# Score exponentials and edge gates kept in PSUM, with the stages in another order

### What does this kernel compute?

```python
# layer 0: attention on the graph
A = jnp.tanh((x @ q) @ (x @ k).T / sqrt(128) / 8.0) * 8.0
A = jnp.exp(A) * adj
out = A / A.sum(-1, keepdims=True) @ x @ v
# layer 1: gated edges
x_h = elu(x @ Wi + bi)
e = sigmoid(a_tgt[:, :, None] + a_src[:, None, :] + be) * mask
agg, self_part = e @ x_h, x_h * e.sum(-1, keepdims=True)
out = concat([elu(concat([agg, self_part]) @ Wn + bn), x_h]) @ Wm + bm
# layer 2: Chebyshev filter with the graph's Laplacian, relu
# layer 3: five gated steps
for _ in range(5):
    m = adj @ h; av = concat([m, m]); u3 = h @ u3_w.T + u3_b
    z, r = sigmoid(av @ w3_w.T + w3_b + u3), sigmoid(av @ w4_w.T + w4_b + u3)
    h = (1 - z) * h + z * tanh(av @ w5_w.T + w5_b + (r * h) @ u5_w.T + u5_b)
```

### What does the change do?

The exponentials of score tiles 2 and 3 go to the slot's `psA` and `psB` rather than back into `E`, and VectorE's product with the adjacency reads them there and writes `E`. The gates of edge tiles 0 and 3 go to `psA`; VectorE reads them there. Both use the same bank, so that ScalarE waits, ahead of gate 3, until VectorE has read gate 0. The four lists of stages are new throughout, with the same stages in them; a few constants made in the first round are tied to VectorE's stages in the order in which they stand. Of the new order only VectorE's and ScalarE's stretch through layers 0 and 1 is shown, before and after; elsewhere it differs in the same manner, in the gated steps too.

```diff
 "scalar", query to self
-query.1 scores01.0 query.2 x0.3 scores01.1 scores23.0 norm3.0- query.3 scores01.2 scores23.1 norm3.1- scores23.2
-norm3.2- scores01.3 scores23.3 norm0.0 norm3.3- x1.0 norm0.1 x1.1 xh.0 norm0.2 xh.1 gates.0 x1.2 edges.0 gates.1 norm0.3
-xh.2 x1.3 edges.1 sums1.0 xh.3 gates.2 edges.2 gates.3 self.0 sums1.1 edges.3 sums1.2 self.1 sums1.3 self.2 self.3
+query.1 scores01.0 x0.2 scores23.0 scores01.1 scores23.1 x0.3 query.2 norm3.0- query.3 norm3.1- scores01.2 scores23.2
+scores01.3 norm3.2- scores23.3 norm0.0 norm3.3- x1.0 norm0.1 x1.1 xh.0 norm0.2 xh.1 gates.0 x1.2 edges.0 gates.1 xh.2
+norm0.3 edges.1 sums1.0 x1.3 gates.2 xh.3 edges.2 sums1.1 gates.3 self.0 edges.3 sums1.2 self.1 sums1.3 self.2 self.3
 "vector", x1 to out1
-sums0.2 spread0.2 x1.0 sums0.3 x1.1 xh.0 spread0.3 xh.1 x1.2 edges.0 xh.2 x1.3 edges.1 xh.3 sums1.0 edges.2 self.0
-sums1.1 edges.3 out1.0 spread1.0 sums1.2 self.1 self.2 sums1.3 out1.1 spread1.1 self.3 out1.2 spread1.2 out1.3 x2.1
+spread0.1 sums0.2 x1.0 spread0.2 sums0.3 x1.1 xh.0 spread0.3 xh.1 x1.2 edges.0 xh.2 edges.1 x1.3 sums1.0 xh.3 edges.2
+self.0 sums1.1 edges.3 out1.0 self.1 sums1.2 spread1.0 self.2 sums1.3 out1.1 spread1.1 self.3 out1.2 spread1.2 out1.3
@@ -298,6 +298,14 @@
 
             return ps[:, 0:(TILES - 1) * DW].rearrange("p (t d) -> p t d", d=DW)
 
+        def exp_tile(s, t):
+
+            return (psA, psB)[t % 2][s][:, :] if t >= 2 else E[s][:, t, :]
+
+        def gate_tile(s, t):
+
+            return psA[s][:, :] if t in (0, TILES - 1) else E[s][:, t, :]
+
         block = ctx.enter_context(nc.Block())
 
         @block.sync
@@ -468,7 +476,7 @@
                     nc.scalar.activation(E[s][:, t, :], ps[:, :], ACT.Tanh, scale=SCORE_SCALE).then_inc(tanh_done[s], 1)
                 for t in tiles:
                     act.wait_ge(tanh_done[s], TILES * r + t + 1)
-                    nc.scalar.activation(E[s][:, t, :], E[s][:, t, :], ACT.Exp, scale=8.0).then_inc(exp_done[s], 1)
+                    nc.scalar.activation(exp_tile(s, t), E[s][:, t, :], ACT.Exp, scale=8.0).then_inc(exp_done[s], 1)
 
             def stage_scores01(s, r):
                 scores(s, r, (0, 1))
@@ -498,7 +506,9 @@
                 act.wait_ge(biased[s], r + 1)
                 act.wait_ge(product[s], PRODUCTS * r + PRODUCT["tgt"])
                 for t in range(TILES):
-                    nc.scalar.activation(E[s][:, t, :], psB[s][:, :], ACT.Tanh, scale=0.5,
+                    if t == TILES - 1:
+                        act.wait_ge(edges_ready[s], 2 * TILES * r + TILES + 1)
+                    nc.scalar.activation(gate_tile(s, t), psB[s][:, :], ACT.Tanh, scale=0.5,
                                          bias=src_bias[s][:, t:t + 1]).then_inc(gate_done[s], 1)
 
             def stage_sums1(s, r):
@@ -679,9 +689,12 @@
                 dve.wait_ge(s_dinv, 1)
                 nc.vector.tensor_scalar(neg_dinv[:, :], dinv[:, :], -1.0, None, ALU.mult).then_inc(s_rest, 1)
 
+
             parts = {("x0", 1): add_weights, ("query", 0): low_adjacency, ("query", 1): copy_weights, ("scores01", 0): test_adjacency,
-                     ("x0", 3): take_flag, ("scores23", 0): layer1_constants, ("scores01", 1): layer2_constants,
-                     ("scores23", 1): gate_constants, ("scores01", 2): state_constants, ("scores23", 2): biases}
+                     ("x0", 3): take_flag}
+            places = [(name, s) for name, s, _ in body("vector")]
+            later = sorted([("scores23", 0), ("scores01", 1), ("scores23", 1), ("scores01", 2), ("scores23", 2)], key=places.index)
+            parts.update(zip(later, (layer1_constants, layer2_constants, gate_constants, state_constants, biases)))
 
             def lo_part(lo, src, hi):
                 return nc.vector.tensor_tensor(lo, src, hi.bitcast(F32), ALU.subtract)
@@ -714,7 +727,7 @@
             def scores(s, r, tiles):
                 for t in tiles:
                     dve.wait_ge(exp_done[s], (TILES + 2) * r + t + 1)
-                    nc.vector.tensor_tensor(E[s][:, t, :], E[s][:, t, :], adjT[:, t, :], ALU.mult).then_inc(edges_ready[s], 1)
+                    nc.vector.tensor_tensor(E[s][:, t, :], exp_tile(s, t), adjT[:, t, :], ALU.mult).then_inc(edges_ready[s], 1)
 
             def stage_scores01(s, r):
                 scores(s, r, (0, 1))
@@ -753,7 +766,7 @@
                 dve.wait_ge(s_mask, 2 * TILES)
                 for t in range(TILES):
                     dve.wait_ge(gate_done[s], TILES * r + t + 1)
-                    nc.vector.scalar_tensor_tensor(out=E[s][:, t, :], in0=E[s][:, t, :], scalar=1.0, in1=edge_mask[:, t, :],
+                    nc.vector.scalar_tensor_tensor(out=E[s][:, t, :], in0=gate_tile(s, t), scalar=1.0, in1=edge_mask[:, t, :],
                                                    op0=ALU.add, op1=ALU.mult).then_inc(edges_ready[s], 1)
 
             def stage_sums1(s, r):
```

More of the change, by code:

```diff
@@ L38 @@
     "tensor": """
[L39 to L46, removed]
@@ L47 @@
-        t1.1 m1.3 t1.0 v1.2 uh1.3 r1.3 rh1.2 m2.1 v1.3 m2.0 rh1.3 t1.2 uh2.1 uh2.0 r2.0 m2.2 uh2.2 t1.3 r2.1 r2.2 v2.0 rh2.0
-        v2.1 m2.3 rh2.1 t2.0 v2.2 rh2.2 uh2.3 r2.3 m3.0 uh3.0 t2.2 v2.3 r3.0 t2.1 v3.0 rh2.3 m3.2 m3.1 uh3.2 t2.3 r3.2 uh3.1
-        rh3.0 v3.2 r3.1
+        uh2.3- r2.3- rh2.2- v2.3- t2.1- uh3.0- r3.0- rh2.3- t2.2- m3.1- v3.0- m3.2- t2.3- rh3.0- uh3.1- r3.1- m3.3- t3.0- v3.1-
+        uh3.2- r3.2- rh3.1- m4.0- v3.2- uh3.3- r3.3- t3.1- v3.3- rh3.2- uh4.0- r4.0- m4.1- t3.2- v4.0- rh3.3- m4.2- uh4.1- r4.1-
@@ new lines @@
+        rh4.0- v4.1- t3.3- uh4.2- r4.2- t4.0- rh4.1- m4.3- v4.2- uh4.3- r4.3- x0.0 t4.1- rh4.2- v4.3- x0.1 query.0 rh4.3- t4.2-
+        query.1 scores01.0 x0.2 scores23.0 t4.3- scores01.1 query.2 scores23.1 x0.3 mix.0 query.3 scores01.2 scores01.3
+        scores23.2 mix.1 scores23.3 mix.2 x1.0 mix.3 x1.1 xh.0 xh.1 gates.0 x1.2 edges.0 gates.1 xh.2 edges.1 agg.0 x1.3 gates.2
+        edges.2 xh.3 sums1.0 agg.1 gates.3 self.0 edges.3 sums1.1 agg.2 out1.0 self.1 sums1.2 agg.3 self.2 out1.1 sums1.3 self.3
@@ new lines @@
+        out1.2 out1.3 x2.1 x2.0 cheb01.1 x2.2 cheb01.0 cheb01.2 x2.3 cheb23.1 cheb23.0 cheb01.3 cheb23.2 cheb23.3 lap1.1 lap1.3
+        lap2.1 lap2.3 x3.0 m0.0 x3.1 uh0.0 m0.1 uh0.1 x3.2 r0.0 r0.1 m0.2 v0.1 x3.3 v0.0 rh0.1 m0.3 uh0.2 uh0.3 rh0.0 r0.2 r0.3
+        t0.1 v0.2 t0.0 v0.3 m1.1 rh0.2 m1.0 rh0.3 uh1.1 r1.1 t0.2 v1.1 t0.3 uh1.0 r1.0 m1.2 v1.0 m1.3 rh1.1 uh1.2 r1.2 rh1.0
+        v1.2 uh1.3 r1.3 rh1.2 t1.1 v1.3 t1.0 m2.1 m2.0 t1.2 rh1.3 uh2.0 r2.0 m2.2 t1.3 v2.0 uh2.1 r2.1 rh2.0 v2.1 m2.3 uh2.2
@@ L50 @@
+        t2.0 r2.2 rh2.1 v2.2 m3.0
     """,
     "scalar": """
-        m4.2- rsplit4.1- v4.1- t3.3- r4.2- x0.0 rh4.1- rsplit4.2- v4.2- m4.3- rh4.2- r4.3- x0.1 rsplit4.3- v4.3- query.0 x0.2
-        rh4.3- query.1 scores01.0 query.2 x0.3 scores01.1 scores23.0 norm3.0- query.3 scores01.2 scores23.1 norm3.1- scores23.2
-        norm3.2- scores01.3 scores23.3 norm0.0 norm3.3- x1.0 norm0.1 x1.1 xh.0 norm0.2 xh.1 gates.0 x1.2 edges.0 gates.1 norm0.3
-        xh.2 x1.3 edges.1 sums1.0 xh.3 gates.2 edges.2 gates.3 self.0 sums1.1 edges.3 sums1.2 self.1 sums1.3 self.2 self.3
@@ L56 @@
[L56 to L63, removed]
@@ L64 @@
-        split3.3 r4.1
+        rh2.1- split2.0- m3.0- r2.3- rh2.2- rsplit2.3- t2.1- v2.3- r3.0- t2.2- rh2.3- split2.1- rsplit3.0- split2.2- v3.0- m3.1-
+        m3.2- t2.3- split2.3- rh3.0- r3.1- split3.0- t3.0- rsplit3.1- v3.1- m3.3- r3.2- rh3.1- m4.0- rsplit3.2- v3.2- r3.3-
+        split3.1- t3.1- rh3.2- rsplit3.3- v3.3- split3.2- r4.0- t3.2- m4.1- rsplit4.0- rh3.3- v4.0- m4.2- split3.3- r4.1- rh4.0-
+        rsplit4.1- v4.1- t3.3- r4.2- rh4.1- rsplit4.2- m4.3- v4.2- r4.3- x0.0 rh4.2- rsplit4.3- x0.1 query.0 v4.3- rh4.3-
@@ new lines @@
+        query.1 scores01.0 x0.2 scores23.0 scores01.1 scores23.1 x0.3 query.2 norm3.0- query.3 norm3.1- scores01.2 scores23.2
+        scores01.3 norm3.2- scores23.3 norm0.0 norm3.3- x1.0 norm0.1 x1.1 xh.0 norm0.2 xh.1 gates.0 x1.2 edges.0 gates.1 xh.2
+        norm0.3 edges.1 sums1.0 x1.3 gates.2 xh.3 edges.2 sums1.1 gates.3 self.0 edges.3 sums1.2 self.1 sums1.3 self.2 self.3
+        norm1.0 norm1.1 x2.1 x2.0 norm1.2 cheb01.1 x2.2 norm1.3 cheb01.0 x2.3 cheb23.1 cheb01.2 cheb01.3 cheb23.0 cheb23.2
@@ new lines @@
+        cheb23.3 lap1.1 lap1.3 norm2.0 x3.0 norm2.1 x3.1 m0.0 norm2.2 m0.1 x3.2 r0.0 r0.1 norm2.3 rsplit0.1 x3.3 v0.1 rh0.1 m0.2
+        rsplit0.0 v0.0 m0.3 rh0.0 r0.2 r0.3 t0.1 split0.1 rsplit0.2 v0.2 t0.0 split0.0 rsplit0.3 v0.3 m1.1 rh0.2 rh0.3 m1.0 r1.1
+        t0.2 rsplit1.1 v1.1 t0.3 r1.0 split0.2 rsplit1.0 m1.2 v1.0 split0.3 rh1.1 m1.3 r1.2 rsplit1.2 v1.2 rh1.0 r1.3 t1.1 t1.0
+        split1.0 rh1.2 split1.1 rsplit1.3 v1.3 m2.0 t1.2 m2.1 rh1.3 split1.2 r2.0 rsplit2.0 v2.0 t1.3 r2.1 m2.2 rh2.0 rsplit2.1
@@ L65 @@
+        v2.1 split1.3 m2.3 t2.0 r2.2 rsplit2.2 v2.2
     """,
     "vector": """
[L67 to L70, removed]
@@ L71 @@
```

(24 more changed lines are left out.)

### What does the profiler show before the change?

The page is one execution under the profiler, slowest core; times in us unless marked ns, Lnnn a source line. Parts: engine busy times, 40 slices in busy tenths (PEclk is TensorE's granted clock), DMA queues, the critical chain, the costliest instruction groups (busy, mean ns, idle before and its releaser), DMA issues.

```text
span 1881.2 us, 27034 instructions
## 1 busy us (share of the span) xinstructions
PE 1786.7 (95%) x9517; PEld 1445.1 (77%) x9517; DVE 1321.8 (70%) x3018; ACT 1447.6 (77%) x2922; POOL 1108.0 (59%) x1175
## 2 busy tenths in 40 slices
PE   6899998999989999899998999999999999989997
PEld 6588886888858888588885888768887688877885
DVE  6875578765877568865687756776677765777656
ACT  5668796788967889678896778966789677886777
POOL 3646647466464674646646566455674556745666
PEclk9999999999999999999999999999999999999998
DMA  2000000000000001000010000100001000000000
GB/s 80 18 1 1 1 18 29 1 1 1 22 25 1 1 1 40 6 1 1 1 46 1 1 1 1 45 1 1 1 1 46 1 1 0 1 23 1 1 1 23
DMA packets 13481, 20.97 MB, mean 11 GB/s; under 512 B 2720, under 2 KB 5024, under 8 KB 13216
## 3 DMA queue, kind: packets, MB, share of 16 engines
q1 hardware_dynamic: 10768, 18.68, 2.9%
q10 hardware_dynamic: 2576, 0.53, 0.1%
HBM read 10.82 MB, written 8.39 MB: 10 GB/s over the span
## 4 chain that ended last, share of the span: by engine, by line
PE 76%; ACT 15%; DVE 6%; issue 1%; POOL 1%; ACTq 1%; POOLq 0%; DVEq 0%
PE psA L1076 8%; PE psA L1077 7%; PE psA L1003 5%; PE psA L885 5%; PE psB L890 5%; PE psB L892 5%; PE psB L891 5%; ACT X L450 4%; PE psA L890 3%; PE psA L892 3%; PE psA L891 3%; ACT E L471 2%; ACT E L468 2%; PE psA L1111 2%; PE psB L1100 2%; PE psB L1102 2%
## 5 line engine op out<-in xcount | busy, mean ns | idle before, releaser
L399 POOL TENSOR_TENSOR xT_lo<-E,xT_hi 128x512 fp32r<-128x512 f32 x160 | 206.7, 1292 | 188.9 <-ACT xT_hi L564 188.9
L1076 PE MATMUL psA<-adjT_hi,nh_hi 128*128 128x512 f32 x640 | 256.2, 400 | 7.0 <-DVE nh_lo L687 6.3
L450 ACT ACTIVATE X<-X,shift,rstd 128x128 f32<-128x128 f32 x512 | 212.4, 511 | 65.1 <-POOL shift L370 65.0
L1077 PE MATMUL psA<-adjT_hi,nh_lo 128*128 128x512 f32 x640 | 253.1, 395 | 0.0
L404 POOL TENSOR_TENSOR S<-S,H 128x512 f32<-128x512 f32 x160 | 211.6, 1324 | 66.0 <-ACT S L560 65.2
L394 POOL TENSOR_TENSOR xT_lo<-H,xT_hi 128x512 fp32r<-128x512 f32 x160 | 209.7, 1315 | 54.3 <-ACT xT_hi L572 32.0
L365 POOL TENSOR_TENSOR neg_mean<-zero_cols,mv 128x4 f32<-128x4 f32 x128 | 33.8, 264 | 276.0 <-DVE mv L703 275.1
L687 DVE TENSOR_TENSOR gT_lo<-psA,gT_hi 128x512 fp32r<-128x512 f32 x160 | 109.1, 686 | 110.9 <-ACT gT_hi L550 110.4
L839 DVE SCALAR_TENSOR_TENSOR E<-E,H 128x512 f32<-128x512 f32 x160 | 133.9, 845 | 74.1 <-ACT E L554 73.8
L1076 PEld LDWEIGHTS psA<-adjT_hi,nh_hi 128*128 128x128 f32 x640 | 120.3, 188 | 42.1 <-DVE nh_lo L687 14.1
L554 ACT ACTIVATE E<-psB,r_bias 128x512 f32<-128x512 f32 x160 | 109.3, 689 | 52.4 <-PE psB L892 52.1
(11 more groups left out here) (230 smaller groups left out, 5470.3 us busy)
## 6 DMA issues: line engine op xcount, KB each, us to landing
xin<-in_x SPq DMA_DIRECT2D x32, 256.0 KB, 2.9
out<-X SPq DMA_DIRECT2D x32, 256.0 KB, 2.0
E<-in_adj SPq DMA_DIRECT2D x1, 1024.0 KB, 7.5
S<-in_L_gnn_w_w SPq DMA_DIRECT2D x3, 128.0 KB, 6.3
S<-in_L_gnn_weight SPq DMA_DIRECT2D x1, 192.0 KB, 7.6
S<-in_L_gnn_u_w SPq DMA_DIRECT2D x2, 64.0 KB, 7.0
Wm_sb<-in_L_gnn_Wm ACTq DMA_DIRECT2D x1, 128.0 KB, 6.2
v_sb<-in_L_gnn_v ACTq DMA_DIRECT2D x1, 64.0 KB, 1.8
```

Of the source, the lines that this page charges most:

```text
L399: nc.gpsimd.tensor_tensor(xT_lo[s][:, :], rh[s], xT_hi[s][:, :].bitcast(F32), ALU.subtract).then_inc(pool_done[s], 1)
L450: last = nc.scalar.activation(X[s][:, t, :], X[s][:, t, :], ACT.Identity, scale=rstd[s][:, t:t + 1], bias=shift[s][:, t:t + 1])
L1076: nc.tensor.matmul(psA[s][:, :], hi, adjT_hi[:, m, :], start=(m == 0), stop=False)
L1077: last = nc.tensor.matmul(psA[s][:, :], lo, adjT_hi[:, m, :], start=False, stop=(exact and m == TILES - 1))
```

### What were the times without the change?

| | before |
|---|---|
| median of 3 runs | 1883.87 us |
| profiled execution: its time / its span | 1883.23 / 1881.2 us |
| TensorE matmul busy | 1786.7 us (95%) |
| ScalarE busy | 1447.6 us (77%) |
| VectorE busy | 1321.8 us (70%) |
| GpSimd busy | 1108.0 us (59%) |
| chain that ended last | PE 76%, ACT 15%, DVE 6% |

### What was expected?

It took TensorE to set the pace in the gated steps, with savings only in its idle time before them. 1883.9 - 3.2 (ScalarE) - 2 (VectorE) - 1 (order) gave about 1878 us, 8 times in 10 within 1864 to 1891.

### Faster or slower?

New time over old: 0.991, so faster.

The changed kernel takes 1866.28 us, the median of four runs (1865.76 to 1867.41), against 1883.84 us before: a ratio of 0.991, 95% interval 0.9899 to 0.9922, or 17.6 us less.

The account below looks back on a forecast made before the run.

Parts of the forecast that it names:

- faster was held the likeliest: Whole kernel: faster by over 0.2% with chance 0.53, within 0.2% with 0.25, slower with 0.22.
- the sum: Whole kernel: 1883.9 less 3.2 (ScalarE), 2 (VectorE) and 1 (new order), about 1878 us.
- ScalarE's 3.2 us: ScalarE's 64 gates and 64 exponentials moved to PSUM: 0.028 and 0.022 us saved on each, 3.2 us in all.
- VectorE's 2: VectorE's edge operations: 64 x 0.16 = 10 us leaves VectorE with gates in PSUM; a fifth, 2 us, counted.
- the best case of the new order, 8: All eight rounds: shifted gaps gain 0 to 8 us; 1 us in all taken as likeliest.
- the gated steps could gain nothing: Gated steps: TensorE is busy 115.91 of 116 us; a new order there can only open a gap.
- zero to a microsecond gained per round: Each round: the new order may shift a gap or two, but cannot shorten the chains holding the gaps.
- the 3.77 us in which it saw TensorE idle: Between mixing and second residual: TensorE idle 3.77 of 35 us, part of what could be saved.
- one slot in four was slow: VectorE's four edge operations: 2.50 us undisturbed, 3.65 in the one slow slot, where alone VectorE comes last.
- the two terms: PSUM destinations: 3.2 us off for ScalarE's writes and 2 us off for VectorE's edge operations.
- The way it gave to a slower kernel: Fourth gate waits for VectorE to read the first: 0.8 us in half of 32 slots, about 1892 us; slower 0.22.

### Why was the prediction right in direction and short in size?

**The main cause.** The change made the kernel 17.6 us faster (1883.84 to 1866.28) because in each of eight rounds TensorE no longer waits ahead of the first slot's aggregation for the layer norm of the fourth slot, and because the gates in PSUM keep VectorE from losing that time again. Neither half does it alone. The new lists of stages with all destinations as before took 1891.47 us, 7.9 us slower than the old kernel beside it; the new destinations with the old lists took 1881.42 us, 2.2 us faster; the new kernel with only the fourth slot's transpose and norm put back ahead of the second slot's edges took 1885.36 us, no faster than the old kernel. With the gates in PSUM, the exponentials back in SBUF and the new lists it took 1866.60 us, 18.7 us less than the old kernel beside it: all of the gain.

**How the two halves depend on each other.** With the fourth slot's transpose out of the way, the second slot's edge operations on VectorE (add one to a gate, multiply by the mask) begin while GpSimd still adds up the first slot's edges. The four of them then took 4.41 us with all gates in SBUF, and about 2.7 us with two of the four in PSUM. The fourth slot's low part, which TensorE needs for its next products, stands behind them in VectorE's list. With the gates in SBUF TensorE waited 1.18 us for it, and the part from the aggregation to the gated steps took 63.7 us in rounds without a fall of the clock, instead of 61.3; 1.4 of these 2.4 us are lost at that wait. The rest comes further on, where the third and fourth slots' edge operations were slow too (3.6 and up to 5.6 us, against 2.5 and 2.8); that these lose it in the same way is likely, but was not shown by a run of its own. The Trainium skill, "SBUF — State Buffer", section "Who interferes with whom", says that a VectorE instruction with two SBUF inputs contends with a GpSimd instruction that reads SBUF, and calls the port pair that the two share an exclusive lock. The trace agrees: an edge operation with both inputs in SBUF that began at 765.59 us, while GpSimd added until 766.58, ended 0.54 us behind that sum and took 1.53 us, and one with an input in PSUM took 0.69 us beside such a sum.

**Where the microseconds came from.** Rounds in which the old kernel's clock did not fall took 229.75 us, the new ones 228.5: about 1.2 us a round, 8.5 us over the seven that can be read. Nearly all the rest is TensorE's clock. In five rounds of the old kernel the granted clock fell from 2.4 to 1.2 GHz about the time of the first slot's aggregation, in the round read after a stretch with TensorE busy for 2.38 of 5 us, and the eight matmuls of the aggregation took 4.90 to 5.30 us instead of 3.60; such rounds were 1.5 us longer, 7.5 us in five. Filling that gap with eight idle matmuls, all else as before, took the falls away and 7.4 us off the time (1877.91 against 1885.28). The new kernel has a shorter gap there, 1.10 us, and no falls behind its start.

**The prediction, point by point.**

- The measured 1866.28 us lies inside the stated 1864 to 1891, and faster was held the likeliest, but the sum does not lead there: with ScalarE's 3.2 us, VectorE's 2 and the best case of the new order, 8, it comes to 1870.7 us. That the range held is owed to its width and in part to luck, since some two fifths of the gain came from the clock, which the sum leaves out.
- It said that the gated steps could gain nothing. Right: TensorE was busy for 115.91 of 116 us before and after.
- It gave the new order "zero to a microsecond gained per round" and took 1 us in all, on the ground that the gaps lie in chains that the order cannot shorten. This is the step that failed. Of the 3.77 us in which it saw TensorE idle between the mixing and the second residual of one round, 2.62 us were one gap, which came back in every round, and that gap was no chain of the first slot's work but an instruction of another slot that stood in the way in TensorE's list. The aggregation comes 2 us earlier without it, and 1.2 us of that reach the end of each round, a little above the upper end of what was given.
- The clock is not in the sum at all, though its mean before stood at 0.992: the rows came from a round in which it did not fall, with 1.00 in every stretch. Its falls were worth 7.4 us when the gap was filled, out of 17.6 (or out of 18.7, against the old kernel timed beside that run).
- It took 3.2 us off for ScalarE's quicker writes. Beside the tiles that stayed in SBUF, the saving on one instruction was a little less than forecast: 21 ns on a gate (forecast 28) and 15 on an exponential (forecast 22). Of that little reached the time: with the exponentials back in SBUF the kernel took 1866.60 us, and a round 0.1 us longer. What the gates' quicker writes gave is not shown apart from VectorE's relief. The Trainium skill, "ScalarE: Activation LUTs", section "Step-by-step: what each stage is for", calls ScalarE's way to PSUM the quicker one; the trace agrees, with 664 ns against 685.
- It counted 2 us for VectorE's relief, as a term by itself that adds to the others, and on the ground that one slot in four was slow. In the same round another slot's four operations took 4.72 us, so two were. By itself, with the old lists, everything in PSUM was worth 2.2 us, less than half of the 5.2 that the two terms came to; the relief's real worth shows only beside the new order, 1891.47 us without it and 1866.28 with it. A sum of separate terms could not show this.
- The way it gave to a slower kernel, ScalarE waiting ahead of the fourth gate for VectorE, did come about: ScalarE waited there in 16 of 32 slots, as it had said, 0.54 us each on the mean, 8.6 us in all. It seems to cost little, as all these waits fall while TensorE is at another slot's aggregation, and the kernel with them has the shortest rounds; a version without them was not tried.

What stays open: what decides whether the clock falls, since the same wait was followed by a fall in some rounds and not in others, and since the new lists with all destinations as before had falls in five rounds too, there about the time of the 1.18 us wait, with TensorE busy, in the round read, for 4.12 of the 5 us ahead and 3.82 of the five in which it fell. Open too is why the part of a round ahead of the gates is 0.4 us shorter with the old lists (160.8 us against 161.2). A kernel with the gates in PSUM and the new order in the edge stretch alone was not run; if it kept these 0.4 us, it would be some 3 us faster, by an estimate from the lengths of the rounds.

### What carries over to other kernels?

Where engines work through fixed lists, look in the critical engine's timeline for an instruction that waits long and that the following ones don't need, and move it behind them; then look at what the work that comes earlier now runs beside. A new order and a new placement of buffers should be tried together as well as each alone: here the order alone made the kernel 7.9 us slower, the placement alone 2.2 us faster, and both 17.6 us faster. A trace whose mean granted clock is below 1 in a kernel that is bound by TensorE should be read stretch by stretch, and in several rounds, since matmuls that follow a thin stretch may be running at half speed in some rounds and not in the one that was read.

### What was not expected of the hardware?

About a wait of 2.62 us, in a stretch with TensorE busy for 2.38 of 5 us, the granted clock fell from 2.4 to 1.2 GHz in five of eight rounds, at 1.5 us a fall; eight matmuls of 128 x 512 with an unread result in the gap, 2.00 us of them, held it in every round. And with the new lists and all gates in SBUF an edge operation of VectorE took up to 1.78 us, 1.53 us in the one read beside a sum of GpSimd's, where undisturbed four took 2.5 us; with one operand in PSUM it stayed at 0.68 to 0.69 us in the changed kernel.
